# Narrow blocks: the hidden layer in two PSUM banks of two parts each, under a newly found instruction order

**Profile.** The page is one execution under the profiler, slowest core; times in us unless marked ns, Lnnn a source line. Parts: engine busy times, 40 slices in busy tenths (PEclk is TensorE's granted clock), DMA queues, the critical chain, the costliest instruction groups (busy, mean ns, idle before and its releaser), DMA issues.

```text
span 752.9 us, 20613 instructions; the slowest of 8 cores (747.9 to 752.9 us)
## 1 busy us (share of the span) xinstructions
PE 724.1 (96%) x8060; PEld 441.0 (59%) x8060; DVE 607.6 (81%) x1509; ACT 564.0 (75%) x1104; POOL 207.9 (28%) x325
## 2 busy tenths in 40 slices
PE   8899999999999999999999999998998989999996
PEld 7555555655555665556565554654866633344996
DVE  4789999988999997999998899964365789993543
ACT  3258898889897889888898988897455557679643
POOL 2213363222421521613322431330112311321000
PEclk9779999999999999999999999999999979999999
DMA  8356223010100301010301020020104220000000
GB/s 174 88 140 178 74 55 94 2 48 3 47 2 9 86 20 31 17 34 9 86 6 45 8 70 2 10 81 13 57 6 113 57 65 2 2 2 2 1 9 7
DMA packets 38557, 33.05 MB, mean 44 GB/s; under 512 B 6976, under 2 KB 33600, under 8 KB 38208
## 3 DMA queue, kind: packets, MB, share of 16 engines
q1 hardware_dynamic: 37600, 30.97, 15.9%
q10 hardware_dynamic: 864, 0.79, 0.5%
HBM read 16.23 MB, written 0.26 MB: 22 GB/s over the span
## 4 chain that ended last, share of the span: by engine, by line
PE 74%; DVE 12%; ACT 6%; issue 5%; DMA 1%; POOL 1%; SPq 0%; POOLq 0%; DVEq 0%; ACTq 0%
PE psum L1457 18%; PE psum L1399 12%; PE psum L1412 9%; DVE parts L1888 7%; PE psum L1428 4%; ACT probs L1750 4%; PE psum L1511 4%; PE psum L1519 4%; PE psum L1581 2%; PE psum L1583 2%; PE psum L1543 2%; PE psum L1482 2%; PE psum L1582 2%; PE psum L1663 2%; PE psum L1570 2%
## 5 line engine op out<-in xcount | busy, mean ns | idle before, releaser
L1750 ACT ACTIVATE probs<-psum 128x512 f32<-128x512 f32 (+1 forms) x736 | 374.1, 598 | 74.5 <-PE psum L1412 39.8
L1888 DVE TENSOR_REDUCE parts<-psum 128x4 f32<-128x512 f32 (+1 forms) x704 | 399.9, 617 | 31.7 <-PE psum L1399 19.1
L1399 PE MATMUL psum<-k_buf,q_buf 64*128 64x512 bf16 (+3 forms) x896 | 201.5, 341 | 4.1 <-DMA q_buf<-q_part 1.6
L1412 PE MATMUL psum<-q_buf,k_buf 64*128 64x256 bf16 (+3 forms) x1408 | 196.5, 275 | 2.7 <-DVE parts L1888 0.9
L1457 PE MATMUL psum<-probs,v_aug 128*18 128x256 f32 (+3 forms) x2816 | 192.4, 386 | 3.6 <-ACT probs L1750 3.0
L1399 PEld LDWEIGHTS psum<-k_buf,q_buf 64*128 64x128 bf16 x896 | 63.2, 94 | 96.4 <-issue 31.5
L1428 PE MATMUL psum<-eye,later 64*128 64x128 bf16 (+1 forms) x1280 | 113.3, 208 | 0.0
L1457 PEld LDWEIGHTS psum<-probs,v_aug 128*18 128x18 f32 x2816 | 64.5, 97 | 69.4 <-issue 25.8
L1412 PEld LDWEIGHTS psum<-q_buf,k_buf 64*128 64x128 bf16 x1408 | 74.7, 95 | 43.0 <-issue 11.5
L1428 PEld LDWEIGHTS psum<-eye,later 64*128 64x128 bf16 x1280 | 84.1, 96 | 20.0 <-issue 2.0
L1263 POOL TENSOR_TENSOR o_rec<-o_sum,minus_one 128x16 f32<-128x16 f32 (+1 forms) x15 | 53.7, 3582 | 37.4 <-DVE o_sum L1923 37.2
(11 more groups left out here) (197 smaller groups left out, 948.6 us busy)
## 6 DMA issues: line engine op xcount, KB each, us to landing
q_buf<-q_part SPq DMA_DIRECT2D x60, 64.0 KB, 2.1
k_buf<-k_part SPq DMA_DIRECT2D x30, 128.0 KB, 2.4
q_buf<-q_part SPq DMA_DIRECT2D x24, 128.0 KB, 2.6
k_buf<-k_part SPq DMA_DIRECT2D x48, 64.0 KB, 2.1
f<-in_layer_f SPq DMA_DIRECT2D x8, 256.0 KB, 3.6
th<-in_tern_h SPq DMA_DIRECT2D x2, 1024.0 KB, 6.6
f<-in_moe_w SPq DMA_DIRECT2D x8, 256.0 KB, 4.1
th<-in_moe_w SPq DMA_DIRECT2D x8, 256.0 KB, 3.3
```

Of the source, the lines that this page charges most:

```text
L1399: mm = nc.tensor.matmul(b[:, col:col + m], queries_of(u)[rows, pair, r * P:(r + 1) * P], k_buf[rows, u.layer % 2, pair, kb * HALF:kb * HAL ...
L1412: mm = nc.tensor.matmul(b[:, col:col + w], k_buf[rows, u.layer % 2, pair, j * P:(j + 1) * P], queries_of(u)[rows, pair, c0:u.W], start=beg ...
L1750: nc.scalar.activation(probs[:, at % PROBS, 0:u.seen(i)], b, ACT.Exp).then_inc(A["exp_done"], 1)
L1888: taken = nc.vector.tensor_reduce(parts[:, r, h, c:c + m // P], b[:, col:col + m].rearrange("p (c k) -> p c k", k=P), op=ALU.max, axis=AX.X)
```

**Old kernel.**

- Time, median of 3 runs: 754.9 us (752.79 to 756.01)
- Profiled execution, its own time: 755.07 us
- Its span on the slowest core: 752.9 us
- Spans of the eight cores: 747.9 to 752.9 us
- TensorE matmul busy: 724.1 us (96%), 8060 instructions
- VectorE busy: 607.6 us (81%)
- ScalarE busy: 564.0 us (75%)
- GpSimd busy: 207.9 us (28%)
- DMA, mean: 44 GB/s
- Granted TensorE clock, mean on the eight cores: 0.978 to 0.988

**Reference program.**

```python
for i in range(L):                      # L = 4, D = 128, F = 512, T = 1024
    xn = layer_norm(x, ln1_w[i], ln1_b[i])
    x = x + mha(xn, mask, in_proj_w[i], in_proj_b[i], out_proj_w[i], out_proj_b[i])
    xn = layer_norm(x, ln2_w[i], ln2_b[i])
    h = jax.nn.gelu(xn @ ffn1_w[i].T + ffn1_b[i], approximate=False)
    x = x + (h @ ffn2_w[i].T + ffn2_b[i])
...
h = silu(x @ w1.T * s1) * (x @ w2.T * s2)
h = gelu(h @ h1.T * t1); h = gelu(h @ h2.T * t2)
x = layer_norm(x + h @ w3.T * s3)
...
x = x + differential_attention(x)
x = layer_norm(x + moe(layer_norm(x)))
```

**Patch.** For a narrow side, two hidden parts are written next to each other in one bank (2 x 256 fp32 columns) and are one item of the plan; ScalarE still makes one copy for each part, with that part's bias, and the bank comes free after the second. Wide sides stay as they were. The plan's prices change: entering whole-array work costs 0.20 instead of 0.10, several fp32 items are cheaper by 0.1, the two halves of the array are two lanes for fills of one item, and a number of `TURNS` now also says from how many open items on no lone fill is issued. `TURNS` is replaced, so the order on all engines is another one from start to end. The diff, cut: the hunks left out take 0.1 off further prices of the tail in the same manner.

```diff
--- before.py
+++ after.py
@@ -75,7 +75,7 @@
...
 TAIL = {"PE": 0.17, "ACT": 0.12, "DVE": 0.08, "POOL": 0.03, "SP": 0.0}
-SWITCH = 0.10
+SWITCH = {"fill": 0.10, "values": 0.105, "full": 0.20}
 TABLE = 1.42
...
@@ -84,12 +84,13 @@
...
 
+LANE = 0.11
 STRETCH = 12.5
 TURNS = (
-    453834, 501439, 733323, 605026, 0, 0, 424109, 0, 0, 0, 544849, 0, 0, 502875, 0, 64596,
-    0, 13871, 901668, 63884, 641676, 195767, 0, 385286, 129365, 0, 0, 347742, 335590, 683408, 91042, 881169,
-    465484, 495837, 952638, 0, 886527, 469901, 0, 208995, 315926, 10115, 0, 925163, 0, 634373, 100439, 545195,
-    40672, 620683, 0, 781470, 875307, 0, 175323,
+    749190, 351710, 0, 947031, 0, 476819, 0, 952896, 264089, 235627, 99251, 671485, 0, 76694, 445874, 105400,
+    19178, 171685, 906110, 423518, 273208, 791923, 782127, 357050, 302276, 0, 409133, 0, 967574, 0, 822589, 740771,
+    848382, 118657, 59299, 296666, 185939, 85658, 782170, 0, 415337, 590893, 0, 477581, 0, 924036, 413269, 267187,
+    285003, 378962, 394218, 292065, 0, 0, 150079,
 )
@@ -235,6 +236,7 @@
...
         self.base = CHAIN_TILES[self.chain][0]
+        self.parts = 4 // self.nt
         self.own = slice(self.base, self.base + self.nt)
...
@@ -276,6 +278,7 @@
     SHARES, RUNS, STARVED, KEEPS = (0.03, 0.06, 0.12, 0.25), (0, -1, 1, 0), (2, 2, 3, 1), (0, 0, 1, -1)
+    SINGLES = (9, 3, 2, 1)
 
...
@@ -284,9 +287,11 @@
...
         self.share, self.run, self.starved, self.keep = 0.0, RUN, 2, KEEP
+        self.single = 9
         if turn:
...
             self.starved, self.keep = self.STARVED[turn // 16 % 4], KEEP + self.KEEPS[turn // 64 % 4]
+            self.single = self.SINGLES[turn // 256 % 4]
 
...
@@ -355,9 +361,13 @@
...
             for e in self.ENGINES:
-                while self.free_at[e] <= now + 1e-9 and self.issue(e, now):
+                while (self.free_at[e] <= now + 1e-9 or e == "PE" and self.half_free(now)) and self.issue(e, now):
                     pass
         return max(self.free_at.values())
+
+    def half_free(self, now):
+
+        return self.lane_next <= now + 1e-9 and min(self.lanes) <= now + 1e-9
 
...
@@ -422,10 +432,16 @@
...
         pick = self.next_fill(can, free)
+        if pick and len(pick) == 1 and self.open["score"] + self.open["turned"] >= self.dice.single:
+            pick = None
         starved = self.open["score"] + self.open["turned"] < self.dice.starved
...
             starved = not starved
-        if not (pick and (starved or 0 < self.fills < self.dice.run)):
+        filling = pick and (starved or 0 < self.fills < self.dice.run)
+        if self.free_at["PE"] > now + 1e-9:
+            if not filling or len(pick) > 1 or self.lanes[self.tasks[pick[0]]["half"]] > now + 1e-9:
+                return False
+        if not filling:
             same = {t for t in can if self.tasks[t]["mode"] == self.mode}
...
@@ -435,21 +451,29 @@
...
                     self.lodge(task, now)
-                begin = now + (SWITCH if self.mode != d["mode"] else 0.0)
+                begin = now + (SWITCH[d["mode"]] if self.mode != d["mode"] else 0.0)
                 self.mode, self.fills = d["mode"], 0
-                self.free_at["PE"] = begin + d["cost"]
+                self.free_at["PE"] = self.lane_next = begin + d["cost"]
+                self.lanes = [self.lane_next] * 2
                 self.finish(task, begin, begin + d["cost"] + TAIL["PE"])
...
             return False
-        begin = now + (SWITCH if self.mode != "fill" else 0.0)
+        begin = now + (SWITCH["fill"] if self.mode != "fill" else 0.0)
         self.mode, self.fills = "fill", self.fills + 1
...
         cost = max(self.tasks[t]["cost"] for t in pick)
-        self.free_at["PE"] = begin + cost
+        if len(pick) == 1:
+            self.lanes[self.tasks[pick[0]]["half"]] = begin + cost
+            self.free_at["PE"], self.lane_next = max(self.lanes), begin + LANE
+            self.events.add(self.lane_next)
+            self.events.add(min(self.lanes))
+        else:
+            self.free_at["PE"] = self.lane_next = begin + cost
+            self.lanes = [self.lane_next] * 2
         for t in pick:
...
@@ -537,24 +561,27 @@
...
             x_ready = [("stats", before, "second", t) for t in range(nt)] if l == 0 else [("add", before, "ffn2")]
-            item(("turn", k), 0.03 + 0.11 * nt, [("normalise", g) for g in sorted({u.stack for u in team})] + behind, ("copy", k, "turn"))
+            item(("turn", k), 0.11 * nt - 0.07, [("normalise", g) for g in sorted({u.stack for u in team})] + behind, ("copy", k, "turn"))
             add("ACT", ("copy", k, "turn"), act_cost(W), [("turn", k)], 0, signals=("emptied",), frees=("turn", k))
...
             add("POOL", ("bias", k), pool_cost(W), x_ready + was + weights, 3, signals=("bias",))
-            item(("proj", k), 0.06 + 0.24 * nt, [("copy", k, "turn")] + weights, ("add", k, "proj"))
+            item(("proj", k), 0.01 + 0.217 * nt, [("copy", k, "turn")] + weights, ("add", k, "proj"))
             add("DVE", ("add", k, "proj"), dve_cost(W), [("proj", k), ("bias", k)], 1, signals=("added",), frees=("proj", k))
             add("POOL", ("bias2", k), pool_cost(W), [("add", k, "proj")], 3, signals=("bias2",))
-            item(("turn_norm", k), 0.03 + 0.11 * nt, norm(k, "first", nt, [("add", k, "proj")]), ("copy", k, "turn_norm"))
+            item(("turn_norm", k), 0.11 * nt - 0.07, norm(k, "first", nt, [("add", k, "proj")]), ("copy", k, "turn_norm"))
             add("ACT", ("copy", k, "turn_norm"), act_cost(W) + 0.17, [("turn_norm", k)], 0, signals=("emptied",),
                 frees=("turn_norm", k))
+            n = a.parts
             for f in range(FT):
-                item(("hidden", k, f), f32_cost(W), [("copy", k, "turn_norm")], ("copy", k, f))
-                add("ACT", ("copy", k, f), act_cost(W) + 0.09, [("hidden", k, f)], 0, signals=("emptied",), frees=("hidden", k, f))
+                if f % n == 0:
+                    item(("hidden", k, f), n * f32_cost(W), [("copy", k, "turn_norm")], ("copy", k, f + n - 1))
+                add("ACT", ("copy", k, f), act_cost(W) + 0.09, [("hidden", k, f // n * n)], 0, signals=("emptied",),
+                    frees=("hidden", k, f // n * n) if f % n == n - 1 else None)
             add("ACT", ("gelu", k), act_cost(FT * W), [("copy", k, f) for f in range(FT)], 0, signals=("gelu",), table="gelu")
             for t in range(nt):
-                add("PE", ("ffn2", k, t), 0.97, [("gelu", k)] + ([("ffn2", k, t - 1)] if t else []), 0,
+                add("PE", ("ffn2", k, t), 0.865, [("gelu", k)] + ([("ffn2", k, t - 1)] if t else []), 0,
                     signals=("full",) if t == nt - 1 else (), takes=t == 0)
...
@@ -573,11 +600,11 @@
...
             weights = late(f"weights{l}") if l else [("landed", 0)]
-            item(("turn2", k), 0.03 + 0.11 * nt, norm(k, "second", nt, here) + weights + (behind if a.ffn is None else []), ("copy", k, "turn2"))
+            item(("turn2", k), 0.11 * nt - 0.07, norm(k, "second", nt, here) + weights + (behind if a.ffn is None else []), ("copy", k, "turn2"))
             add("ACT", ("copy", k, "turn2"), act_cost(W) + 0.17, [("turn2", k)], 0, signals=("emptied",), frees=("turn2", k))
...
             item(("k", k), f32_cost(W), [("copy", k, "turn2")], ("k_out", k))
-            item(("v", k), 0.06 + 0.24 * nt, [("copy", k, "turn2")], ("v_out", k))
+            item(("v", k), 0.01 + 0.217 * nt, [("copy", k, "turn2")], ("v_out", k))
             behind2 = a.prev is not None and a.prev.project is not None
...
@@ -625,7 +652,7 @@
...
             add("POOL", ("sum_up", n), 0.15, [("split", n)], 1, signals=("summed",))
-        add("PE", ("turn_max", n), 0.06, [("split", n)], 1, signals=("ring_full",), takes=True)
+        add("PE", ("turn_max", n), 0.06, [("split", n)], 1, signals=("ring_full",), takes=True, mode="values")
         add("DVE", ("max_out", n), 0.13, [("turn_max", n)] + ([("max_rows", n - 2)] if n >= 2 else []), 0, signals=("ring_free",),
...
@@ -1508,8 +1535,10 @@
...
                     pe.wait_ge(C["emptied"], value("emptied", ("copy", k, "turn_norm")))
-                    nc.tensor.matmul(dst[:, 0:a.W], f1[:, a.ffn, f * P:(f + 1) * P], turned_of(a), start=True, stop=True)\
-                        .then_inc(C["full"], 1)
+                    for i in range(a.parts):
+                        mm = nc.tensor.matmul(dst[:, i * a.W:(i + 1) * a.W], f1[:, a.ffn, (f + i) * P:(f + i + 1) * P], turned_of(a),
+                                              start=True, stop=True)
+                    mm.then_inc(C["full"], 1)
 
...
@@ -1684,8 +1713,9 @@
...
                     a = sides[k]
-                    item = ("hidden", k, name) if name in range(FT) else (name, k)
-                    src, dst, bias_, scale_ = bank_of(item)[:, 0:a.W], turned_of(a), 0.0, 1.0
+                    at = name % a.parts if name in range(FT) else 0
+                    item = ("hidden", k, name - at) if name in range(FT) else (name, k)
```

(20 more changed lines are left out.)

**After the run.** About level: a run takes 0.47% more time than it did.

The changed kernel takes 758.79 us (median of 11 runs); the kernel before, timed beside it, 754.9 us. The ratio is 1.0047, 95% interval 1.0032 to 1.0061: slower by half a per cent. The ratios are taken over executions in the faster of two states that every kernel here shows, the medians over all of them. The profiled execution has a span of 755.6 us on its slowest core, against 752.9 us.

The account below looks back on a forecast made before the run. The prediction took TensorE to bound the kernel and summed 754.9 - 1 (merge) - 5 (new order, causal layers) - 1 (tail) to about 748 us, range 740 to 757.

Parts of the forecast that it names:

- TensorE bounds the causal layers, and its work can pack tighter: Causal layers, 60 to 540 us: the new order saves half-empty TensorE time and switches, estimated at 4 to 5 us.
- The row given for a lone item: Causal layers: a 512-column score said to occupy its half of the array alone from 127.83 to 128.07 us.
- The merge saves about 1 us by fewer entries: Eight narrow sides: two items instead of four save at most two 0.13 us entries each, 2.1 us in all, likely 1.
- The row with one part alone and three together: Narrow side: one hidden matmul alone took 0.63 us, three in a row 0.50 each, so splitting one off costs 0.13 us.
- The new order gains another 1 us in the tail: Tail, where TensorE stands idle 5.8 of 80 us: the new order was to save 1 us.
- The strongest way to the other side: New order makes ScalarE or VectorE late: 8 us of new waits, 759 us; slower by over 0.5% was given 0.16.

**Why the prediction was wrong.**

The main cause: the new order makes the causal layers 5.1 us shorter and everything behind them 9.2 us longer, in the mean of eight cores. What lies behind them is cut here into a middle stage (4.3 us longer) and a last stage (4.9 us longer); the cut is the end of the first of the ternary network's two big layers, for the second half of its tokens. With merged parts, the new order up to the end of the causal attention and the old one behind it, the kernel took 749.2 us (ratio 0.9944 to the kernel before); with the new order behind that point too it took 758.8 us (1.0047); with the old order ahead of that point and the new one behind it, 766.7 us (1.0177). The two losses are of like size: with only the middle put back 753.6 us, with only the last stage put back 754.5 us.

- **TensorE bounds the causal layers, and its work can pack tighter: right.** The prediction gave 5 us for it. Measured were 5.1 us less than before and 6.3 us less than with the parts merged in the old order (513.3 against 507.0 us, in the mean of eight cores). In the order that the plan builds, lone fills go from 296 to 152 (188 to 80 of them in the causal part), and entries to whole-array work from 164 to 153 when the maxima's transposes, which the plan now files under values, are counted alike; TensorE's busy time falls by 13 us. How much of the gain each of the two gives was not measured. The row given for a lone item, the score at 127.83 us, is not one: a turned score starts 0.01 us behind it, as in a pair. The plan's counts bear the argument and that row does not.
- **The merge saves about 1 us by fewer entries: wrong, and small.** With the order kept and only the parts merged, the kernel was 0.2% slower (1.0002 to 1.0041), 1.2 us in the causal part. There was little to save: in the old order of the plan 13 of the 16 pairs of parts stood next to each other already, and the merge takes away only 2 of the 164 entries, where the prediction allowed for 16. The row with one part alone and three together was not typical. What exactly it costs was not taken apart; the bank that is held until the second copy is one candidate.
- **The new order gains another 1 us in the tail: this is the step that failed.** It was carried over from the causal layers without a row of its own for the tail: 5.8 us of idle time from 600 to 680 us were taken for room to gain, and the stretch from 505 to 565 us was not looked at. The tail lost 9.2 us in its place: the term was -1 and measured +9.2. What failed is the step from "tighter where TensorE is full" to "tighter everywhere": behind the causal layers the time is set by chains of dependent work, and there the new order takes work out of the gaps and puts other work into the chain.
- **The strongest way to the other side, 8 us of waits for ScalarE and VectorE at 759 us, met the time but not the place, which is luck.** It was argued from the load of these engines in the causal layers. The stretch from 60 to 420 us grew only from 2.5 to 5.2 us of idle time. The waits that decide lie behind them.

How the middle loses 4.3 us (5.3 against the old middle behind the same causal part, 61.5 us). It is a chain with little beside it: gates, SiLU and split, first layer, GELU and split, second layer; a split is a high part made by ScalarE and then a low part made by VectorE. The last narrow block's own items (projection, norm, hidden parts, second product) are the only other work there. The old order has them in the two gaps of the chain, the second product of 1.95 us right between the layers, and TensorE waits 0.8 and 0.6 us ahead of the first layer and 0.5 us ahead of the second. The new order is earlier with the block and runs its items during the gates and the first layer, where TensorE was busy anyway; then it waits 1.4 and 0.7 us ahead of the first layer, 0.5 in it and 2.6 us ahead of the second. About 1 us of the last wait comes from VectorE's order: the low part of the last split could have started at 535.9 us, when ScalarE was done with the high part, but a norm of the last narrow block stands first, and VectorE waits 0.8 us on GpSimd for it. So it started at 536.8 us and took 0.7, and moving the transpose that TensorE waited for would not have brought the second layer forward. No run moved the norm alone.

The waits also cost clock, but not each of them on each core. On the slowest core, behind the 2.6 us wait, 512-column matmuls start 0.43 us apart for over 3 us, the lower of the clock's two levels (1.2 GHz), then 0.23 us (2.4 GHz); behind the 1.4 and 0.7 us waits eight hidden records took 3.56 us, where five cores took 1.97. It is the one core that lost clock in both places. Five others lost it behind the 2.6 us wait only and two behind the shorter ones only. With matmuls on zeros in the waits the spacing was 0.23 us from the start on the slowest core of that kernel too, the granted clock from 505 to 565 us was 1.00 on all eight cores, and the middle was 1.7 us shorter. The Trainium skill ("TensorE: Matmul & The Clock Gate", Part 1) says that the throttled state is the default and that activity releases it; this case's runs agree as far as matmuls on zeros in the waits kept the clock at its higher level. The same part of the Trainium skill gives starts 426.7 ns apart at the low level and 215.7 ns at the high one for 512 columns; the trace has 0.43 us, and 0.23 us, a little more than that.

How the last stage loses 4.9 us is read from the traces. Busy time in three stretches of core 1, before and then after:

```profile
640.00:660.00 20.00, 18.54 (x210) 7.63 (x207) 20.00 (x39) 15.73 (x31) 9.21 (x12) 1.00 0.01 2
660.00:680.00 20.00, 19.41 (x213) 8.66 (x208) 18.92 (x44) 16.42 (x34) 1.59 (x6) 1.00 0.01 2
680.00:700.00 20.00, 18.46 (x220) 13.05 (x217) 4.09 (x17) 16.68 (x37) 3.60 (x3) 1.00 0.01 2
```

```profile
640.00:660.00 20.00, 17.20 (x195) 7.16 (x198) 20.00 (x39) 14.27 (x30) 9.27 (x12) 1.00 0.00 1
660.00:680.00 20.00, 17.97 (x172) 7.56 (x164) 18.51 (x42) 11.96 (x25) 1.21 (x3) 0.83 0.01 2
680.00:700.00 20.00, 18.09 (x234) 10.44 (x231) 3.42 (x16) 19.45 (x41) 4.07 (x5) 1.00 0.01 2
```

Behind the length of the stretch stand the busy times of TensorE, its weight loads, VectorE, ScalarE and GpSimd, each with its count of records, and then the granted clock. VectorE, which finds the score maxima, is full until about 680 us in both, and behind that ScalarE's exponentials end the stage. Before, ScalarE had done more of them by then: 32.2 us of work from 640 to 680, against 26.2 after. After, turned scores come late (ScalarE waits for them 20.5 us between 600 and 700 us, 11.7 before), TensorE runs at 0.83 of its clock from 660 to 680, and from 680 to 700 us ScalarE is busy 19.5 of 20 us with what was left over. The other cores show the same: ScalarE's wait for turned scores is 11.7 to 15.4 us on every core of the four kernels whose last stage has the old order, and 19.8 to 23.1 us on every core of the four with the new one. The granted clock from 660 to 680 us goes with it: 1.00 on all cores with the old order, 0.83 on three cores and 0.91 on five in the changed kernel. That the order of this stage costs 3 to 5 us is shown by putting it back alone; that it does so by the late exponentials is the reading of these rows. How much of it is the lower clock is open, as no run changed either by itself.

Why an order that was found by search is worse is explained only in part by the plan's prices. With the same prices for all, the plan ends at 737.3 for the merged parts in the old order, at 732.6 for the new order, and at 728.8 for the new order followed by the old one behind the causal layers (these are return values of the plan for the fixed orders, not times of a chip). The chip took 755.9, 758.8 and 749.2 us. So the plan has a part of the loss in it: by its own prices the old order behind the causal layers is 3.8 us shorter, 1.9 in the middle and 1.9 in the last stage, where the mean spans of the chip differ by 9.4 us (754.3 against 744.9). The order that was taken lacks that better tail, and the plan alone could have shown it. The other 5.6 us are what the plan does not see: it misses 26.2 us of the changed kernel's time and 18.6 us of the old order's. It has no price for a clock that falls behind a wait, and it holds TensorE to be waiting 1.9 us ahead of the second layer where the chip waited 2.6.

**What to carry to other kernels.**

Look at each stage by itself before a saving is carried from one to the next: where TensorE is full, a tighter order gains what it saves, but in a chain of dependent layers independent work is worth most in the gaps, and running it earlier empties them. A new order for a whole program is best taken apart by cutting it: new early part with old late part, and the reverse, showed here in two runs a gain of 0.56% hidden in a loss of 0.47%. The same mixtures can be put through the plan first: here it would have shown 3.8 us of the tail's loss. What it has no price for, such as the clock behind a wait, only the chip shows.

**What the hardware showed beyond that.**

The length of a stage followed its order and hardly what came before: the middle in the new order took 66.8, 66.7 and 67.1 us in three kernels that started it between 507 and 515 us, in the old order behind the new causal part 61.5 and 61.5 us. And what a short wait costs in clock differs between cores with the same waits of 1.4, 0.7 and 2.6 us. In the changed kernel seven cores had a granted clock of 0.97 from 505 to 565 us and a middle of 66.0 to 66.8 us, and one had 0.94 and 68.4 us. With only the last stage put back, one core kept 1.00 and took 65.1 us, as long as the cores with zeros in the waits. So a clock loss read from the slowest core alone (3.5 us) was twice what the mean gave back (1.7 us), though near what that core itself gave back (3.3 us).
